# Four graph-attention layers: the turned adjacency kept in DRAM by the first layer and loaded by the second and fourth

## The diff under test

L0 loads a piece of 512 rows by 128 columns instead of 128 rows by 512 columns, turns it raw, copies it to `edge_t`, stores it from there to a new DRAM tensor `adj_turned`, and makes the factor in place in `edge_t` after the store has landed. L1 and L3 load each piece of `adj_turned` straight into `edge_t`, with a semaphore for each piece, and make their factor there; they turn nothing and have no copies by ScalarE. `weigh` waits for its own piece, not for eight. Jobs other than maxima come right behind the third maximum of a step instead of behind the last.

```diff
             def load_adj(b, nh, job):
-                c, mh = et_job(job)
-                wait_from(sp, et_ready, et_no(b, nh, job) - 1)
-                r0 = (nh * HC + c) * P
-                sp.dma_start(adj_sb[job % 2][:, :],
-                             adj[bass.ds(b, 1), r0:r0 + P, mh * HALF:(mh + 1) * HALF].rearrange("o p m -> (o p) m")
-                             ).then_inc(adj_loaded[job % 2], DMA)
+                cols = slice(job * P, (job + 1) * P)
+                if is_l0:
+                    wait_from(sp, et_turned, et_no(b, nh, job) - 1)
+                    sp.dma_start(adj_sb[job % 2][:, :].rearrange("p (c m) -> p c m", m=P),
+                                 adj[bass.ds(b, 1), nh * HALF:(nh + 1) * HALF, cols].rearrange("o (c p) m -> p (o c) m", p=P)
+                                 ).then_inc(adj_loaded[job % 2], DMA)
+                else:
+                    weighed = step_no(b - 1, 1, nh * NC + job) + 1
+                    for ready in probs_ready:
+                        wait_from(sp, ready, weighed)
+                    sp.dma_start(et[:, job, nh * HALF:(nh + 1) * HALF],
+                                 adj_t[bass.ds(b, 1), cols, nh * HALF:(nh + 1) * HALF].rearrange("o k q -> (o k) q")
+                                 ).then_inc(adj_loaded[nh * NC + job], DMA)
+
+            def store_adj_t(b, nh, job):
+                sp.wait_ge(et_raw, et_no(b, nh, job) + 1)
+                sp.dma_start(adj_t[bass.ds(b, 1), job * P:(job + 1) * P, nh * HALF:(nh + 1) * HALF].rearrange("o k q -> (o k) q"),
+                             et[:, job, nh * HALF:(nh + 1) * HALF]).then_inc(et_stored[job % 2], DMA)
...
+            def turn_store_l0(b, nh, job):
+                store_adj_t(b, nh, job)
+                if job < NC - 2:
+                    load_adj(b, nh, job + 2)
...
-                if s < 8:
+                if is_l0 and s < 8:
                     others.append(("et", 0, 1, s))
...
-            if g == 1 and s >= 8:
+            if is_l0 and g == 1 and s >= 8:
                 others.append(("et", 1, 0, s - 8))
...
+        def second_jobs(maxima, others):
+
+            return maxima[2:3] + others + maxima[3:]
...
             def turn_adj(b, nh, job):
-                pe.wait_ge(adj_ready, et_no(b, nh, job) + 1)
-                tile = small_slot(et_ready, et_no(b, nh, job) + 1)
+                pe.wait_ge(adj_loaded[job % 2], (b * 8 + nh * 4 + job // 2 + 1) * DMA)
+                tile = small_slot(et_raw, et_no(b, nh, job) + 1)
...
-                    for j in maxima[2:] + others:
+                    for j in second_jobs(maxima, others):
                         do_job(b, j)
...
             def edge_factor(b, nh, job):
                 n = et_no(b, nh, job)
-                tile = adj_sb[job % 2][:, :]
...
+                tile = et[:, job, nh * HALF:(nh + 1) * HALF]
+                if is_l3:
+                    dve.wait_ge(adj_loaded[nh * NC + job], (b + 1) * DMA)
+                    dve.tensor_scalar(tile, tile, 1e-8, None, ALU.max).then_inc(et_ready, 1)
+                    return
+                dve.wait_ge(et_stored[job % 2], (b * 8 + nh * 4 + job // 2 + 1) * DMA)
+                dve.wait_ge(edge_exp_ready, n + 1)
+                dve.scalar_tensor_tensor(out=tile, in0=tile, scalar=1.0 / 3.0, in1=edge_exp[:, :],
+                                         op0=ALU.add, op1=ALU.mult).then_inc(et_ready, 1)
...
             def weigh(b, g, s):
...
-                dve.wait_ge(et_ready, et_no(b, nh, 7) + 1)
+                dve.wait_ge(et_ready, et_no(b, nh, mc) + 1)
```

More of the change, by code:

```diff
@@ L33 @@
 DMA = 16
-def et_job(job):
-    return job // 2, job % 2
 X_TURNS = {6: ((0, 0), (0, 1)), 11: ((1, 0), (1, 1))}
@@ L44, with prologue_jobs @@
 WEIGHT_LOADS = {"L0": (8, 8), "L1": (9, 0), "L3": (3, 3)}
-def prologue_jobs():
+def prologue_jobs(turns_adj):
     jobs = []
     for v in range(MAX_UNITS // 2):
-        if v in (12, 14, 17, 19, 22, 24, 27, 29):
+        if turns_adj and v in (12, 14, 17, 19, 22, 24, 27, 29):
             jobs.append(("et", sum(what == "et" for what, _ in jobs)))
@@ L70, in edge_jobs, with attention_layer @@
     if g == 0:
-        return [(0, 1, s + 1)] if s < 7 else []
-    return [(1, 0, s - 7)] if 7 <= s < 15 and not last else []
-def attention_layer(nc, sems, name, x_in, x_out, adj, w, ident, ones, sums_d, recips_d):
+        return [(0, 1, s)] if s < NC else []
+    return [(1, 0, s - NC)] if s >= NC and not last else []
+def attention_layer(nc, sems, name, x_in, x_out, adj, adj_t, w, ident, ones, sums_d, recips_d):
     is_l0, is_l1, is_l3 = name == "L0", name == "L1", name == "L3"
@@ L105, in attention_layer @@
         xbuf = sb("x_rows", [P, HC, D])
-        adj_sb = [sb(f"adj{i}", [P, HALF]) for i in range(2)]
         split_hi = [sb(f"split_hi{i}", [P, N], F32R) for i in range(2)]
@@ L127, in attention_layer @@
             bg = sb("bg", [2, 1])
-            adj_floor = sb("adj_floor", [P, 1])
             ca_hi, ca_lo = sb("ca_hi", [2, N], F32R), sb("ca_lo", [2, N], F32R)
@@ L139, in attention_layer @@
             bf1, bf2_bc = sb("bf1", [P, FC]), sb("bf2_bc", [P, D])
+            adj_sb = [sb(f"adj{i}", [P, HALF]) for i in range(2)]
             edge_exp, edge_bias = sb("edge_exp", [P, HALF]), sb("edge_bias", [P, 1])
@@ L145, in attention_layer @@
             y.insert(0, xbuf)
+        if is_l1:
+            adj_floor = sb("adj_floor", [P, 1])
         if is_l3:
@@ L161, in attention_layer @@
         res_loaded = [sem(f"res_loaded{j}") for j in range(2 if is_l0 else 1)]
-        adj_loaded = [sem(f"adj_loaded{i}") for i in range(2)]
-        adj_exp, adj_ready = sem("adj_exp"), sem("adj_ready")
-        et_turned, et_ready = sem("et_turned"), sem("et_ready")
+        adj_loaded = [sem(f"adj_loaded{i}") for i in range(2 if is_l0 else 2 * NC)]
+        et_ready = sem("et_ready")
+        if is_l0:
+            et_turned, et_raw, edge_exp_ready = sem("et_turned"), sem("et_raw"), sem("edge_exp_ready")
+            et_stored = [sem(f"et_stored{i}") for i in range(2)]
         xln_mv, xln_var, xln_rstd, xln_done = (sem(f"xln_{c}") for c in ("mv", "var", "rstd", "done"))
@@ L357, in _ @@
                                  w[n].rearrange("(k p) i -> p k i", p=P)).then_inc(w_raw_loaded, DMA)
-            load_adj(0, 0, 0)
-            load_adj(0, 0, 1)
+            if is_l0:
+                load_adj(0, 0, 0)
+                load_adj(0, 0, 1)
             load_x(0, 1)
@@ L379, in _ @@
                 stack(0, 0, h)
[L380 to L383, removed]
+            if is_l0:
+                for job in range(2, 8):
+                    load_adj(0, 0, job)
+                    store_adj_t(0, 0, job - 2)
+                store_adj_t(0, 0, 6)
+                load_adj(0, 1, 0)
+                store_adj_t(0, 0, 7)
+                load_adj(0, 1, 1)
+            else:
+                if is_l3:
+                    sp.wait_ge(w_turned, 4)
+                for job in range(NC):
+                    load_adj(0, 0, job)
+            def turn_store_l0(b, nh, job):
+                store_adj_t(b, nh, job)
+                if job < NC - 2:
+                    load_adj(b, nh, job + 2)
             def graph(b, first, last):
@@ L394, in graph @@
                     norm_dma(b - 1, 3, 0)
-                load_adj(b, 1, 2)
+                if is_l0:
+                    turn_store_l0(b, 1, 0)
+                else:
+                    load_adj(b, 1, 0)
+                    load_adj(b, 1, 1)
                 if here:
@@ L400, in graph @@
                     load_residual(b - 1)
-                load_adj(b, 1, 3)
+                if is_l0:
+                    turn_store_l0(b, 1, 1)
+                else:
+                    load_adj(b, 1, 2)
+                    load_adj(b, 1, 3)
                 if here:
@@ L407, in graph @@
                     load_x(b + 1, 0)
-                load_adj(b, 1, 4)
+                if is_l0:
+                    turn_store_l0(b, 1, 2)
+                else:
+                    load_adj(b, 1, 4)
                 if not (first or is_l0):
@@ L411, in graph @@
                 for s in range(5, STEPS):
-                    if s < 8:
+                    if is_l0 and s < 10:
+                        turn_store_l0(b, 1, s - 2)
+                    elif not is_l0 and s < 8:
                         load_adj(b, 1, s)
@@ L436, in graph @@
                     stack(b + 1, 0, 3)
-                    load_adj(b + 1, 0, 0)
-                    load_adj(b + 1, 0, 1)
+                    if is_l0:
+                        load_adj(b + 1, 0, 0)
+                        load_adj(b + 1, 0, 1)
                 norm_dma(b, 1, 2)
@@ L443, in graph @@
                 for s in range(8, STEPS):
-                    if 9 <= s < 15 and not last:
-                        load_adj(b + 1, 0, s - 7)
+                    if is_l0 and s >= 9 and not last:
+                        turn_store_l0(b + 1, 0, s - 9)
+                    elif not is_l0 and not last:
```

(89 more changed lines are left out.)

## What the kernel has to compute

```python
# L0: softmax of (q.k/sqrt(32) + 2*adj - 1), times (0.25 + 0.75*adj), normalised again,
#     @ V, @ Wo + residual, layer norm, feed-forward with gelu, + residual
# L1: softmax of (q.k/sqrt(32) + a_i + c_j + log(adj + 1e-9)) @ V + x
# L3: softmax of (q.k/sqrt(32) + log(clip(adj, 1e-8))) @ V, @ Wo + bo, layer norm of (x + ...)
x = _L0_gnn_ref(x, adj, ...)
x = _L1_gnn_ref(x, adj, ...)
x = _L2_gnn_ref(x, adj, ...)
x = _L3_gnn_ref(x, adj, ...)
```

## Where the time went without the edit

| | |
|---|---|
| time, median of 3 runs (lowest to highest) | 6396.21 us (6394.86 to 6400.35) |
| the profiled execution / its span | 6406.59 / 6404.8 us |
| TensorE busy | 5403.8 us, 84% |
| VectorE busy | 3870.9 us, 60% |
| GpSimd busy | 2577.7 us, 40% |
| ScalarE busy | 2533.7 us, 40% |
| load of a 256 KB adjacency piece, issue to landing | 2.9 us |
| store of a 512 KB piece of a layer's output, issue to landing | 3.0 us |

### Its profile

The page is one execution under the profiler, slowest core; times in us unless marked ns, Lnnn a source line. Parts: engine busy times, 40 slices in busy tenths (PEclk is TensorE's granted clock), DMA queues, the critical chain, the costliest instruction groups (busy, mean ns, idle before and its releaser), DMA issues. The chain is left out here.

```text
span 6404.8 us, 80592 instructions
## 1 busy us (share of the span) xinstructions
PE 5403.8 (84%) x26368; PEld 2814.3 (44%) x26368; DVE 3870.9 (60%) x5682; ACT 2533.7 (40%) x3028; POOL 2577.7 (40%) x1277
## 2 busy tenths in 40 slices
PE   6888888888888977888898988587778888888886
PEld 3444444535344443444444444476634444444442
DVE  6756465564656426666666675365566676667664
ACT  2434334252434423444444444354334433443443
POOL 2424233242424323555555455200124554455446
PEclk7999999998989987999999999788879989998998
DMA  3212122121212012322323222232222222322230
GB/s 98 57 40 70 37 58 57 40 61 49 64 36 70 27 37 64 87 68 64 87 65 91 57 77 60 80 112 85 87 69 80 59 70 64 89 59 69 64 83 28
DMA packets 269700, 419.67 MB, mean 66 GB/s; under 512 B 63235, under 2 KB 161923, under 8 KB 269315
## 3 DMA queue, kind: packets, MB, share of 16 engines
q1 hardware_dynamic: 269314, 414.47, 23.4%
HBM read 225.59 MB, written 35.13 MB: 41 GB/s over the span
## 5 line engine op out<-in xcount | busy, mean ns | idle before, releaser
L1257 POOL TENSOR_TENSOR L_probs<-L_probs,L_edge_t 128x1024 f32<-128x1024 f32 x768 | 1833.8, 2389 | 2459.7 <-ACT L_probs L839 2459.6
L1011 DVE TENSOR_REDUCE L_max_part<-L_small 128x1 f32<-128x512 f32 x2880 | 1859.4, 684 | 1351.1 <-PE L_small L564 1333.4
L564 PE MATMUL L_small<-L_k_stack,L_q_stack 96*128 96x512 f32 (+1 forms) x2880 | 1228.4, 492 | 244.5 <-DVE L_max_part L1011 210.3
L839 ACT ACTIVATE L_probs<-L_big 128x1024 f32<-128x1024 f32 x768 | 785.8, 1023 | 1151.4 <-PE L_big L595 1149.9
L1056 DVE TENSOR_TENSOR L_probs<-L_big,L_edge_t 128x1024 f32<-128x1024 f32 x768 | 937.5, 1221 | 357.7 <-ACT L_big L839 347.7
L595 PE MATMUL L_big<-L_q_stack,L_k_stack 98*128 98x512 f32 (+1 forms) x3072 | 1039.8, 456 | 125.0 <-DVE L_probs L1056 48.5
L564 PEld LDWEIGHTS L_small<-L_k_stack,L_q_stack 96*128 96x128 f32 (+1 forms) x2880 | 549.5, 202 | 1000.5 <-DVE L_max_part L1011 707.8
L609 PE MATMUL L_pv<-L_probs,L_v 128*32 128x512 f32 x6144 | 873.1, 642 | 0.3
L615 PE MATMUL L_rowsum<-L_probs,ones 128*32 128x512 f32 x6144 | 830.2, 613 | 0.0
L839 ACT ACTIVATE L_big<-L_big 128x1024 f32<-128x1024 f32 x768 | 785.7, 1023 | 18.0 <-PE L_big L595 17.3
L595 PEld LDWEIGHTS L_big<-L_q_stack,L_k_stack 98*128 98x128 f32 (+1 forms) x3072 | 586.2, 210 | 402.3 <-DVE L_probs L1056 119.0
(11 more groups left out here) (119 smaller groups left out, 4781.5 us busy)
## 6 DMA issues: line engine op xcount, KB each, us to landing
L_adj<-in_adj SPq DMA_DIRECT2D x384, 256.0 KB, 2.9
L_q_stack<-L_split_hi SPq DMA_DIRECT2D x384, 128.0 KB, 2.6
L_k_stack<-L_split_hi SPq DMA_DIRECT2D x384, 128.0 KB, 2.4
L_adj<-in_adj SPq DMA_DIRECT2D x64, 512.0 KB, 3.7
L_q_stack<-L_split_lo SPq DMA_DIRECT2D x192, 128.0 KB, 2.6
L_k_stack<-L_split_lo SPq DMA_DIRECT2D x192, 128.0 KB, 2.4
L_recip_bc<-recips_by_row SPq DMA_DIRECT2D x96, 256.0 KB
x_after_L<-L_y SPq DMA_DIRECT2D x40, 512.0 KB, 3.0
```

Of the source, the lines that this page charges most:

```text
L564: pe.matmul(tile[:, :], qs[g][0:k_max, h, c * P:(c + 1) * P], ks[g][0:k_max, h, mh * HALF:(mh + 1) * HALF], start=True, stop=True).then_in ...
L839: act.activation(out, tile[:, :], ACT.Exp).then_inc(exp_done, 1)
L1011: dve.tensor_reduce(max_part[:, h * NC + c, mh:mh + 1], tile[:, :], AX.X, ALU.max).then_inc(max_taken, 1)
L1257: pool.tensor_tensor(pr, pr, et[:, mc, None, nh * HALF:(nh + 1) * HALF].to_broadcast([P, 2, HALF]), ALU.mult).then_inc(probs_ready[0], 1)
```

## Forecast, written ahead of the run

TensorE was taken to set the pace in the second and fourth layers until VectorE comes next. Sum: 6396 - 269 (turns in steps) - 10 (early turns) + 40 (losses) - 10 (first layer), about 6147 us, range 6080 to 6225.

## On the chip

The edit saved 2.8% of the run time.

The kernel takes 6217.73 us (median of 4 runs, 6208.6 to 6222.72) against 6398.28 us before (4 runs taken with them, 6394.86 to 6402.36): a ratio of 0.9716, 95% interval 0.9704 to 0.9727, 181 us won. The forecast was 6147 us with a range to 6225 us.

What follows compares the result with a forecast made beforehand.

Steps and rivals of the forecast that it cites:

- The forecast's first step: Second layer, fourth alike: TensorE sets the pace, busy 285.03 of 320 us, so work off it wins time until VectorE comes next.
- The price of 1.12 us a turn: Second layer: from scores to scores, a step with a turn takes 5.12 us, one with four maxima and no turn 4.00 us.
- 269 us: Second and fourth layers: gain from the 240 of 256 turns that lie in steps.
- The 40 us taken off for such losses: Taken off the gain: VectorE is close to its limit, keeps the fourth layer's clamp, and some steps have a fifth maximum.
- the loads are not on the path: Second and fourth layers: loads have the same bytes and come early, so they were counted as no gain.
- the 16 turns ahead of the first steps: Second and fourth layers: turns before the first step, put at perhaps 10 us won.
- The first layer (L0) was forecast to win 10 us: First layer: same work in another order, plus and minus 20 us, on balance 10 us won.
- The order that was to spare a wait for a slot: First layer: the turn stands between two maxima and no longer waits for the weighting, sparing part of the slot wait.
- a wait of VectorE for its landing: First layer: a store is added and VectorE waits for it to land, counted within the plus and minus 20 us.
- The fear that each of 128 pieces would stall the path: First layer, strongest way to slower: some 2.5 us stall per chunk, 320 us, about 6470 us; slower had chance 0.03.

## Looking back

### Why the prediction was right in its range, and which of its steps failed

The kernel went from 6398.28 to 6217.73 us, 181 us won. The main cause: in the second and fourth layers (L1, L3) the turn of an adjacency piece no longer takes a place, at the end of a step, in the ring of two small PSUM slots through which TensorE hands the scores for row maxima to VectorE. When that place alone was taken again, with one transpose instead of four, the kernel took 6350.48 us, 133 us of the gain lost; with all four transposes 6394.12 us, another 44 us. With all four transposes put back but without a place, in the middle of the step and in a slot that the next maximum overwrites, it took 6199.71 us: no loss.

- The forecast's first step was that TensorE sets the pace in L1, so that work taken off it is worth its time. This step failed. TensorE was busy 285 of 320 us there, but its work for the turns, all put back, cost nothing over the kernel: 0.22 us in a plain step, which came back in other steps, where it filled waits and the granted clock was higher. What cost was the place in the order in which it stood: the turn was last in the step, had to wait 0.55 us until VectorE had read the maximum before last, and the next scores stood behind it. In the kernel before:

```profile
3308.28 0.66 PE L527 MATMUL L_small<-ident,L_adj 128*128 128x128 f32 x4 [0.55 <-DVE L_max_part L1011]
```

  A step takes 4.15 us without the turn, 4.37 us with its work alone, 4.82 us with its place and one transpose, 5.13 us with both. How much a place in the middle of the step would cost in L1 and L3 was not run, so the place and its position are not told apart there; in L0, where the turn has a place and was moved to the middle, a plain step fell only from 5.12 to 4.97 us.
- The price of 1.12 us a turn, read as step lengths of 5.12 and 4.00 us, held both the work and that wait, and came from one pair of steps; in the median of L1's plain steps it is 5.20 against 4.17 us, 1.03 us. The plain steps bear it out nearly: 5.12 to 4.15 us. Times 240 turns it is 269 us, and that is too much: place and work together were worth 6394.12 - 6217.73 = 176 us, 0.74 us a turn. Steps with a fifth maximum won only about 0.5 us (5.72 to 5.22 us in the median of a graph), since there the fifth maximum keeps the wait for the slot, and the last three steps of a graph in L3 became longer, by 26 us in all. The 40 us taken off for such losses were too few.
- In those last steps of L3 the turn had filled TensorE's waits. From step 12 of a graph's second phase to the next graph it took 39.60 us before, 42.10 us after and 39.10 us with the work put back, and the granted clock tells why (length, TensorE, its weight loads, VectorE, ScalarE, GpSimd busy, clock, DMA share, GB/s). Of the kernel before:

```profile
5724.60:5764.20 39.60, 36.32 (x192) 17.94 (x191) 17.44 (x27) 17.04 (x22) 13.44 (x7) 1.00 0.31 81
```

of the kernel after:

```profile
5572.80:5614.90 42.10, 38.55 (x174) 17.24 (x173) 18.82 (x29) 14.89 (x17) 13.93 (x6) 0.88 0.23 56
```

and with the work put back:

```profile
5557.80:5596.90 39.10, 35.63 (x190) 17.89 (x188) 17.91 (x29) 14.81 (x17) 14.28 (x6) 1.00 0.24 60
```

- That the loads are not on the path was wrong, to the kernel's good. With place and work back but the new loads kept, L1 and L3 together were still 48.7 us shorter than before (1680.2 + 1778.3 against 1700.8 + 1806.4 us). In the old L3, VectorE's clamp of a piece (its maximum with 1e-8) waited 3.82 us for one load that SyncE had issued late (at 5358.23 us), and the step took 7.91 us (scores at 5357.18 and 5365.09 us):

```profile
5361.23 0.47 DVE L1004 TENSOR_SCALAR L_adj<-L_adj 128x512 f32<-128x512 f32 x1 [3.82 <-DMA L_adj<-in_adj]
```

  Over 4700 to 6200 us of the old kernel such waits came to 24.8 us, in the new L3 to 1.0 us. In L3 the 28 us that were kept can be placed: with place and work back and the new loads, the step with that load takes 5.11 instead of 7.91 us in the median of a graph and the one behind it 5.12 instead of 6.67 us, which makes 27 us. The 21 us of L1 stay open; they hold the 16 turns ahead of the first steps too, which were not put back. The wait piece by piece is not it, since with the wait for all eight pieces back the kernel took 6225.53 us. By the medians of the timed runs the 48.7 us would be some 32, since both profiled executions lie off their medians.
- The first layer (L0) was forecast to win 10 us and lost 22.8 us. The order that was to spare a wait for a slot did spare part of it in a plain step (5.12 to 4.97 us), but it delays the last maximum of a phase, behind which TensorE then waited 2.16 instead of 1.03 us: with the order back L0 took 2352.9 instead of 2377.4 us and the kernel 6201.01 us. The store was in the forecast as a wait of VectorE for its landing, and such waits are there, 2.11 and 3.58 us long; without the store L0 took 2350.4 us and the kernel 6205.59 us. The fear that each of 128 pieces would stall the path did not come true: VectorE waited for 16 landings, 40.8 us in all.

Sum in the profiles: 121.3 us for the place with a quarter of the work, 41.4 us for the rest of the work behind it, 48.7 us for loads and what else hung on the old way, less 22.8 us in L0 and 2.5 us in the untouched third layer: 186 us, the difference of the two spans (6404.8 - 6218.8). The forecast of 249 us was right in direction and the time just inside its range, 7 us from its end. Of the 71 us that the time was off, 33 us are L0, and 28 us are L1 and L3, for which the forecast had 269 + 10 - 40 = 239 us and the profiles show 211; the rest is the third layer and the distance of the profiled executions from the medians. The 28 us hide two larger misses: the turns in the steps, forecast at 269 - 40 = 229 us, brought 121.3 + 41.4 = 163 us, 66 us too few; and the loads, put at nothing, with the 16 early turns, put at 10 us, brought 49 us, 39 us more. That the two largely cancel, and the time still fell inside the range, is luck.

### What to carry to other kernels

Before work is priced by an engine's busy time, ask whether it also takes a place in a small ring of buffers that another engine empties: here the place at the end of the step, with a quarter of the work, cost 133 us, and all of the work without a place, in the middle of the step, nothing. Work that fits between two users of a buffer, into a slot that is free anyway, can be left where it is; work that stands last in a step, behind a wait, is paid in full and holds up what follows. When jobs are put in another order to spare one wait, look at the last instance of a phase too, where something waits for the end of the series.

### What the runs showed of the hardware that was not expected

More work on TensorE (the transposes put back, without a place) made the kernel no slower and L3 23 us shorter in the profiles, and the granted clock stayed up: over 4720 to 6000 us it was 0.91 in the kernel after and 0.95 with the transposes put back. A fall came after short idle times between groups of matmuls. In L3 after the change TensorE waited 1.27 us for ScalarE, issued two scores and two maxima, and the same eight matmuls that take 1.06 us at 2.4 GHz took 1.93 us, at 1.2 GHz:

```profile
5584.83 0.73 PE L643 MATMUL L_big<-L_q_stack,L_k_stack 98*128 98x512 f32 x2 [1.27 <-ACT L_split_hi L866]
5585.40 0.63 PE L612 MATMUL L_small<-L_k_stack,L_q_stack 96*128 96x512 f32 x2
5585.97 1.93 PE L657 MATMUL L_pv<-L_probs,L_v 128*32 128x512 f32 x8
```

With the transposes put back, the same place runs at full speed:

```profile
5569.79 0.73 PE L650 MATMUL L_big<-L_q_stack,L_k_stack 98*128 98x512 f32 x2 [0.83 <-ACT L_split_hi L879]
5570.36 0.62 PE L612 MATMUL L_small<-L_k_stack,L_q_stack 96*128 96x512 f32 x2
5570.91 1.07 PE L664 MATMUL L_pv<-L_probs,L_v 128*32 128x512 f32 x8
...
5582.18 0.28 PE L631 MATMUL L_small<-ident,L_neg_max 128*32 128x128 f32 x1 [1.53 <-DVE L_neg_max L1073]
5582.39 1.07 PE L664 MATMUL L_pv<-L_probs,L_v 128*32 128x512 f32 x8
```

The length of the last wait does not decide it alone: 1.53 us of waiting for VectorE there, and the eight matmuls behind it still took 1.07 us.

The Trainium skill, page "TensorE: Matmul & The Clock Gate", section "A second HAM failure mode: psum-queue depth-cycling", says of one measured bf16 kernel that TensorE's short idle times between groups of matmuls, as it goes round its PSUM banks in each iteration, came often enough to make its clock swing between its two levels. The trace agrees as far as short idle times go: 0.88 in the last steps of L3 after the change, 1.00 in the same steps with the work put back. No run here shows that going round PSUM banks is the cause; the waits in the rows are for ScalarE and VectorE.
